# One stage of a graph network's kernel: three sums to a PSUM bank, a second set of banks, waits for a whole bank, and edge tiles read as runs of whole records from two queues

### What does this kernel compute?

```python
def _seg_mean(vals, idx, num_nodes):
    s = jax.ops.segment_sum(vals, idx, num_segments=num_nodes)
    cnt = jax.ops.segment_sum(jnp.ones((vals.shape[0],), vals.dtype), idx, num_segments=num_nodes)
    return s / jnp.maximum(cnt, 1.0)[:, None]
...
feat_in = h @ W_in.T + b_in
feat_out = h @ W_out.T + b_out
a_in = _seg_mean(feat_in[src], dst, N)
a_out = _seg_mean(feat_out[dst], src, N)
h = _gru_cell(concatenate((a_in, a_out), axis=1), h, ...)
...
messages = relu(concatenate([h[row], h[col], bond_emb]) @ W1 + b1) @ W2 + b2
h_new = segment_sum(messages * sigmoid(bond_emb @ Wa + ba), row, num_segments=N)
return h + h_new
...
x = _layernorm(x + _L0_gnn_ref(x, ...))
x = _layernorm(x + _L1_gnn_ref(x, ...))
```

### Which lines change?

- Sums by source: three and two of them lie in one bank each, and there are two sets of two banks, for even and odd steps. Sums by destination: three banks that hold three, three and two.
- VectorE and TensorE wait once for each bank instead of once for each sum, and VectorE's order is: adds of a bank by source, 0/1 matrices for the next tiles, adds of a bank by destination, and so on. The 0/1 matrices of the sums by destination are built two steps ahead instead of one.
- A partition takes its four neighbouring records of a tile as one run of 722 words (2888 bytes) instead of four pieces of 131 words (524 bytes); the run includes the 66 words between that the pieces left out.
- SyncE issues three of the five tiles of a step, ScalarE two, each with its own loads of the starts.

Matmuls, adds, gathers and their shapes stay as they are.

```diff
...
 XW = PIECES // 2
+P3W = (NB + 1) * XW + 8
 HEAD = 2
...
 
-        self.p3 = sb("p3", [P, NB + 1, XW])
-        self.p3_flat = self.p3[:, :, :].rearrange("p a b -> p (a b)")
-        self.p3_b = self.p3_flat.bitcast(BF16).rearrange("p (b d) -> p b d", d=PIECES)
+        self.p3 = sb("p3", [P, P3W])
+        self.p3_flat = self.p3[:, :]
         self.p3_x = self.p3_flat[:, 0:(NB + 1) * D].rearrange("p (b d) -> p b d", d=D)
...
                                                 c.sem("s_out_added"))
-    PAIRS, IN_BANKS, W = HALF // 2, 2, D + 1
-    GROUPS = ((0, 3), (3, QPS))
+    W = D + 1
+    GROUPS, IN_GROUPS = ((0, 3), (3, QPS)), ((0, 3), (3, 6), (6, HALF))
+    IN_BANKS, OUT_BANKS = len(IN_GROUPS), len(GROUPS)
     gath = c.part(0, DEEP * W).rearrange("p (k r) -> p k r", k=DEEP)
...
     assert top + LOOK * 2 * HALF <= RINGW
-    win = c.spare[:, 0:2 * QPS * QW * WIN].rearrange("p (j k r) -> p j k r", j=2 * QPS, k=QW)
+    top += LOOK * 2 * HALF
+    FOUR, NEAR, RUN = QW * REC, 8, QW * REC - IDS
+    first = (NB + 1) * (D + 1)
+    assert first + (NEAR - 1) * FOUR + RUN <= P3W and top + (2 * QPS - NEAR) * FOUR <= RINGW
+    near = c.p3_flat[:, first - IDS:first - IDS + NEAR * FOUR].rearrange("p (j k r) -> p j k r", j=NEAR, k=QW)
+    far = c.part(top, (2 * QPS - NEAR) * FOUR).rearrange("p (j k r) -> p j k r", k=QW, r=REC)
+    wins = lambda a, b: near[:, a:b, :, :] if b <= NEAR else far[:, a - NEAR:b - NEAR, :, :]
+    run_of = lambda j: (c.p3_flat[:, first + j * FOUR:first + j * FOUR + RUN] if j < NEAR else
+                        c.part(top + (j - NEAR) * FOUR + IDS, RUN))
     lo_out = c.small[:, 24:24 + QPS * QW]
     in_bank = [c.bank[n] for n in range(IN_BANKS)]
-    out_bank = [c.bank[IN_BANKS + n][:, 0:W] for n in range(QPS)]
+    out_bank = [[c.bank[IN_BANKS + n * OUT_BANKS + h] for h in range(OUT_BANKS)] for n in range(2)]
+    out_of = lambda g, h, j: out_bank[g % 2][h][:, (j - GROUPS[h][0]) * W:(j - GROUPS[h][0] + 1) * W]
     with nc.Block() as block:
...
             def load_windows(u, g, edges):
-                starts = slot_values(c, mybir.EngineType.SP, S_STARTS, u * QPS, QPS)
-                for h, (a, b) in enumerate(GROUPS):
-                    for j in range(a, b):
-                        sp.wait_ge(s_agg_out, u * QPS + (j + 1))
-                        sp.dma_start(win[:, g * QPS + j, :, :],
-                                     edges[bass.ds(starts[j], QUADROWS), IDS:REC].rearrange("(p k) r -> p k r", k=QW)
-                                     ).then_inc(s_win[2 * g + h], 16)
+                a, b = GROUPS[0]
+                starts = slot_values(c, mybir.EngineType.SP, S_STARTS, u * QPS + a, b - a)
+                for j, start in zip(range(a, b), starts):
+                    sp.wait_ge(s_agg_out, u * QPS + (j + 1))
+                    sp.dma_start(run_of(g * QPS + j),
+                                 edges[bass.ds(start, QUADROWS), :].rearrange("(p k) r -> p (k r)", k=QW)[:, IDS:FOUR]
+                                 ).then_inc(s_win[2 * g], 16)
 
...
                         load_windows(u, g % 2, edges)
-                        sp.wait_ge(s_agg_in, u * PAIRS + GRPS * PAIRS)
+                        sp.wait_ge(s_agg_in, u * IN_BANKS + GRPS * IN_BANKS)
                         load_ids(u + LOOK - 1, (g + LOOK - 1) % LOOK)
...
                 sp.wait_ge(s_ids[g], 16 * (QSTEPS // LOOK + (1 if g < LOOK - 1 else 0)))
+
+        @block.scalar
+        def _(act):
+            def load_windows(u, g, edges):
+                a, b = GROUPS[1]
+                starts = slot_values(c, mybir.EngineType.Activation, S_STARTS, u * QPS + a, b - a)
+                for j, start in zip(range(a, b), starts):
+                    act.wait_ge(s_agg_out, u * QPS + (j + 1))
+                    act.dma_start(run_of(g * QPS + j),
+                                  edges[bass.ds(start, QUADROWS), :].rearrange("(p k) r -> p (k r)", k=QW)[:, IDS:FOUR]
+                                  ).then_inc(s_win[2 * g + 1], 16)
+
+            for n, edges in enumerate(c.edges):
+                with act.Fori(n * (QSTEPS // 2 // 2), (n + 1) * (QSTEPS // 2 // 2)) as i:
+                    for g in range(2):
+                        load_windows(i * 2 + g, g, edges)
+            load_windows(QSTEPS, 0, c.edges[1])
 
...
                 step.link(nc.vector.tensor_tensor(
-                    lo.rearrange("p (j k) -> p j k", k=QW), win[:, g % 2 * QPS + a:g % 2 * QPS + b, :, 0],
+                    lo.rearrange("p (j k) -> p j k", k=QW), wins(g % 2 * QPS + a, g % 2 * QPS + b)[:, :, :, IDS],
                     c.blk_s[:, bass.ds(i * (LOOK * QPS) + ((g + LOOK * ahead) * QPS + a), b - a)]
...
             def add_in(u, r, blocks):
-                dve.wait_ge(s_agg_in, u * PAIRS + (GRPS * PAIRS + r + 1))
-                for k in range(2 * r, 2 * r + 2):
+                a, b = IN_GROUPS[r]
+                dve.wait_ge(s_agg_in, u * IN_BANKS + (GRPS * IN_BANKS + r + 1))
+                for k in range(a, b):
                     to = c.acc[:, bass.ds(blocks[k], 1), :].rearrange("p o d -> p (o d)")
-                    dve.wait_ge(s_acc_in, u * HALF + (k + 2 * IN_BANKS))
-                    nc.vector.tensor_tensor(to, in_bank[r % IN_BANKS][:, k % 2 * W:(k % 2 + 1) * W], to,
-                                            ALU.add).then_inc(s_acc_in, 1)
-
-            def add_out(u, j, blocks):
-                dve.wait_ge(s_agg_out, u * QPS + (2 * QPS + j + 1))
-                to = c.sum_out[:, bass.ds(blocks[HALF + j], 1), :].rearrange("p o d -> p (o d)")
-                dve.wait_ge(s_acc_out, u * QPS + (j + QPS))
-                nc.vector.tensor_tensor(to, out_bank[j], to, ALU.add).then_inc(s_acc_out, 1)
+                    dve.wait_ge(s_acc_in, u * HALF + (k + HALF))
+                    nc.vector.tensor_tensor(to, in_bank[r][:, (k - a) * W:(k - a + 1) * W], to, ALU.add).then_inc(s_acc_in, 1)
+
+            def add_out(u, g, h, blocks):
+                a, b = GROUPS[h]
+                dve.wait_ge(s_agg_out, u * QPS + (2 * QPS + b))
+                for j in range(a, b):
+                    to = c.sum_out[:, bass.ds(blocks[HALF + j], 1), :].rearrange("p o d -> p (o d)")
+                    dve.wait_ge(s_acc_out, u * QPS + (j + 2 * QPS))
+                    nc.vector.tensor_tensor(to, out_of(g, h, j), to, ALU.add).then_inc(s_acc_out, 1)
 
             prepare_in(0, 0)
+            prepare_in(0, 1)
             for h in range(2):
...
                     u, g1, ahead = i * LOOK + g, (g + 1) % LOOK, (g + 1) // LOOK
-                    prepare_in(i, g1, ahead)
                     blocks = slot_values(c, mybir.EngineType.DVE, S_BLOCKS, u * MIX, HALF + QPS)
-                    add_out(u, 0, blocks)
+                    add_out(u, g, 0, blocks)
+                    prepare_out(i, g1, 0, ahead)
                     add_in(u, 0, blocks)
-                    add_out(u, 1, blocks)
-                    add_out(u, 2, blocks)
+                    add_out(u, g, 1, blocks)
+                    prepare_out(i, g1, 1, ahead)
                     add_in(u, 1, blocks)
-                    prepare_out(i, g1, 0, ahead)
-                    add_out(u, 3, blocks)
                     add_in(u, 2, blocks)
-                    add_out(u, 4, blocks)
-                    add_in(u, 3, blocks)
-                    prepare_out(i, g1, 1, ahead)
+                    prepare_in(i, (g + 2) % LOOK, (g + 2) // LOOK)
             step.end(QSTEPS // LOOK)
-            dve.wait_ge(s_acc_in, HS + 2 * IN_BANKS)
-            dve.wait_ge(s_acc_out, QSTEPS * QPS + QPS)
+            dve.wait_ge(s_acc_in, HS + HALF)
+            dve.wait_ge(s_acc_out, QSTEPS * QPS + 2 * QPS)
 
...
                     pool.wait_ge(s_ids[g], 16 * i + 16)
-                    pool.wait_ge(s_agg_in, i * (LOOK * PAIRS) + PAIRS * (g + 1))
+                    pool.wait_ge(s_agg_in, i * (LOOK * IN_BANKS) + IN_BANKS * (g + 1))
                     pool.sem_inc(s_go, 1)
...
         def _(pe):
-            pe.sem_inc(s_agg_in, GRPS * PAIRS)
+            pe.sem_inc(s_agg_in, GRPS * IN_BANKS)
             pe.sem_inc(s_agg_out, 2 * QPS)
-            pe.sem_inc(s_acc_in, 2 * IN_BANKS)
-            pe.sem_inc(s_acc_out, QPS)
+            pe.sem_inc(s_acc_in, HALF)
+            pe.sem_inc(s_acc_out, 2 * QPS)
             pe.wait_ge(s_zero, 2)
 
-            def sum_out(u, g, j):
-                for h, (a, b) in enumerate(GROUPS):
-                    if j == a:
-                        pe.wait_ge(s_hot_out, u * 2 + (h + 1))
-                pe.wait_ge(s_acc_out, u * QPS + (j + 1))
-                for k in range(QW):
-                    last = nc.tensor.matmul(out_bank[j], hot_out[:, j * QW + k, :], win[:, g % 2 * QPS + j, k, 2:2 + W],
-                                            start=(k == 0), stop=(k == QW - 1))
-                last.then_inc(s_agg_out, 1)
+            def sum_out(u, g, h):
+                a, b = GROUPS[h]
+                pe.wait_ge(s_hot_out, u * 2 + (h + 1))
```

(30 more changed lines are left out.)

### Where does the old version spend its time?

One profiled execution on the slowest core, in us unless ns is written; L12 is line 12 of the kernel. 1 busy time (PEld: TensorE's weight loads), 2 busy tenths in 40 slices (PEclk: granted clock), 3 DMA queues, 4 the chain that ended last, 5 costly groups with the idle time before them and its releaser, 6 DMA issues. The chain is left out here.

```text
span 18677.0 us, 273184 instructions
## 1 busy us (share of the span) xinstructions
PE 10276.2 (55%) x65727; PEld 9105.8 (49%) x65728; DVE 6802.6 (36%) x21937; ACT 3233.5 (17%) x8136; POOL 9626.5 (52%) x10125
## 2 busy tenths in 40 slices
PE   3333334445545545456666668666666656665665
PEld 2333334444444444445555555555555555555555
DVE  5333333333333333335555555333333333333334
ACT  0000001111111111100000003222222222222223
POOL 4666655555655555554444441344444444444443
PEclk8555557777777776767777778777777777777777
DMA  7411122222222222234444443222222222222224
GB/s 233 149 48 47 47 52 83 83 81 84 85 82 85 83 84 82 82 99 122 125 123 122 123 123 50 65 51 51 51 51 51 54 63 51 51 51 51 51 51 66
DMA packets 2218170, 1489.22 MB, mean 80 GB/s; under 512 B 1359045, under 2 KB 2013029, under 8 KB 2216290
## 3 DMA queue, kind: packets, MB, share of 16 engines
q0 software_dynamic: 377360, 782.89, 14.9%
q1 hardware_dynamic: 1796360, 583.64, 13.8%
q10 hardware_dynamic: 44230, 120.70, 1.8%
HBM read 1114.20 MB, written 483.77 MB: 86 GB/s over the span
## 5 line engine op out<-in xcount | busy, mean ns | idle before, releaser
L1736 POOL DMA_INDIRECT p<-q_rows,small x3432 | 3243.8, 945 | 3991.8 <-ACT p L1826 2466.4
L1774 PE MATMUL bank<-ring 128*128 128x256 f32 x3432 | 1559.6, 549 | 2232.8 <-ACT ring L1815 2211.5
L1131 POOL DMA_INDIRECT ring<-in_x,ring x1664 | 1572.6, 945 | 1612.3 <-PE bank L1161 1123.2
L999 POOL DMA_INDIRECT edges_a<-ring,small x1664 | 1599.5, 961 | 1173.0 <-issue 510.0
L999 POOL DMA_INDIRECT edges_b<-ring,small x1664 | 1599.2, 961 | 1128.3 <-issue 489.3
L894 DVE CUSTOM_DVE_ANT_0 ring<-bank,ring 128x99 f32<-128x99 f32 x3328 | 667.2, 257 | 3714.8 <-remote 3301.3
L752 POOL DMA_INDIRECT ring<-in_x,ring x1664 | 1572.7, 945 | 861.7 <-issue 487.1
L916 PE MATMUL bank<-ring,after 128*128 128x99 bf16 x3328 | 571.3, 262 | 2483.8 <-DVE small L894 2170.5
L1150 PE MATMUL bank<-p,ring 128*128 128x129 f32 x8320 | 1551.7, 340 | 694.4 <-issue 500.3
L1774 PEld LDWEIGHTS bank<-ring 128*128 128x128 f32 x3432 | 778.0, 280 | 2326.1 <-issue 2324.9
L1150 PEld LDWEIGHTS bank<-p,ring 128*128 128x128 f32 x8320 | 1394.8, 251 | 764.3 <-issue 762.8
(11 more groups left out here) (273 smaller groups left out, 17623.4 us busy)
## 6 DMA issues: line engine op xcount, KB each, us to landing
p<-edges_b SPq DMA_DIRECT2D x525, 262.0 KB
p<-edges_a SPq DMA_DIRECT2D x520, 262.0 KB
ring<-bonds_by_dst SPq DMA_DIRECT2D x3344, 32.0 KB
bonds_by_dst<-in_bond ACTq DMA_DIRECT2D x5, 20625.0 KB
ring<-edges_b SPq DMA_DIRECT2D x1920, 33.0 KB
ring<-edges_a SPq DMA_DIRECT2D x1792, 33.0 KB
p<-q_rows,small POOLq DMA_INDIRECT x3432
ring<-in_x,ring POOLq DMA_INDIRECT x3328
```

Source lines behind the costliest of these rows:

```text
L999: pool.indirect_dma_start(out=c.edges[s], out_offset=bass.IndirectOffsetOnAxis(ap=pos[:, k:k + 1], axis=0), in_=rec[:, k, :], in_offset=No ...
L1131: pool.indirect_dma_start(out=gath[:, at, 0:D], out_offset=None, in_=c.ins["x"], in_offset=bass.IndirectOffsetOnAxis(ap=ids[g][:, 0, k:k + ...
L1736: pool.indirect_dma_start(out=gath[g][:, k, :], out_offset=None, in_=c.q_dram, in_offset=bass.IndirectOffsetOnAxis(ap=gidx[g][:, k:k + 1], ...
L1774: nc.tensor.matmul(x_bank[q][:, r * 2 * D:(r + 1) * 2 * D], bond_t[n][:, pair, :], wide, start=True, stop=False, skip_group_check=True)
```

### How fast was the old version?

| | value |
|---|---|
| time, median of 3 (lowest to highest) | 18862.18 us (18846.65 to 18879.01) |
| the profiled execution's own time | 18678.68 us |
| its span | 18677.0 us |
| granted TensorE clock, mean of the span | 0.725 |
| TensorE, VectorE, ScalarE, GpSimd busy, share of the span | 55%, 36%, 17%, 52% |
| the changed stage in the trace | 8155 to 11354 us |

### What did the forecast say?

The prediction took VectorE's work, halt and instruction gaps (13.1 us a step) as the limit; with 0.3 us of waits the step falls from 15.4 to about 13.4 us, 208 times, about 420 us saved: 18440 us, range 18100 to 18790.

### What happened to the run time?

Run time went down by 2.1%.

The changed kernel took 18463.07 us (median of 4, 18405.16 to 18469.77) against 18854.42 us of the kernel before beside it; the ratio is 0.9785, 95% interval 0.9772 to 0.9799. From its first to its last instruction the changed stage took 2820.0 us instead of 3218.5 us, 13.56 instead of 15.47 us for each of 208 steps. These 398.5 us are the gain (18854.42 - 18463.07 = 391 us).

What follows compares the result with a forecast made beforehand.

Steps and rivals of the forecast that it cites:

- a loop of waits, not throughput, sets the step: Changed stage, 208 steps of 15.4 us: no engine is full (TensorE 9.9, VectorE 7.8, GpSimd 7.6 us), so waits set the step.
- the bank wait of TensorE: TensorE waits 2.2 us a step for VectorE's adds to free a bank of sums by destination; the new banks remove it.
- the limit that remains: VectorE after the change: 7.8 us of work, 4.8 us of halt and waits between instructions, 13.1 us a step.
- 4.8 us of halt: VectorE stands still 4.8 us a step before an add of the sums by source; expected to stay.
- half a microsecond between instructions: Estimated gap between VectorE's instructions, counted in its 13.1 us a step.
- a floor of 9.9 us: GpSimd's eight gathers a step at 0.94 + 0.30 us each, taken as lower than VectorE's limit.
- the forecast's sum: VectorE's 13.1 us plus 0.3: step from 15.4 to about 13.4 us, saving 2.0 us 208 times, about 420 us.
- 0.3 us of further waits: Added to VectorE's 13.1 us a step for waits on TensorE that remain.
- a delay behind the tile traffic: VectorE's halt ends 0.9 us after five tiles landed; probably instructions or table values are held up behind their burst.
- the tile part: Tile loads: a quarter of the packets but 262 KB growing to about 361, so little gain; two queues worth nothing countable.
- credit for the second set of banks by source: Second set of banks and third bank by destination together take away TensorE's 2.2 us a step.
- The way to end slower: 38% more tile bytes lengthen burst and halts by 1 us a step, about 19070 us; chance of slower 0.09.

### Why the time came out as forecast, and which steps behind it did not

**The main cause.** The kernel became 2.15% faster (18854 to 18463 us, ratio 0.9785) because TensorE's last sums by destination no longer wait for VectorE's adds of their own step. In the kernel before, eight sums went in pairs through two PSUM banks, so the last pair needed a bank that VectorE had just emptied. GpSimd's next eight gathers wait for these sums. With three banks the wait between two runs of gathers fell from 5.6 to 3.5 us, and the step from 15.47 to 13.56 us, 208 times. With two banks put back alone, and all the rest as changed, the kernel took 18811 us beside 18812 us of the kernel before, and the wait was 5.5 us again. So the third bank is needed for the whole gain; whether it would have been enough with VectorE's old order and a wait for each sum is not shown, and with the new order two banks cost TensorE more (6.5 us of waiting a step) than they did before (some 2 us).

**Right: a loop of waits, not throughput, sets the step, and the bank wait of TensorE goes.** The forecast took 2.2 us a step off for that wait. The waits of the changed kernel no longer have it, and with the new banks, waits and order but the old tiles the step fell by 1.51 us, of 1.91 us for the whole change.

**Wrong: which loop it is.** The forecast named VectorE as the limit that remains, 7.8 us of work, 4.8 us of halt and half a microsecond between instructions, 13.1 us in all, and set GpSimd aside with a floor of 9.9 us. But GpSimd's gathers are part of what sets the step. With half of them left out, and all matmuls, adds and tiles kept, the step fell from 13.56 to 10.23 us; with 10 of 28 matmuls left out it fell only to 12.71 us. This is not a ring of waits that the program states: the gathers run four steps ahead, and the sums began 29 us or more after their rows had landed. What ties the two is that TensorE's last sums and VectorE's adds mostly go on only after a run of gathers (2.0 us after it in the median of the changed kernel), and that the next run waits for sums. (The 9.9 us of a run and the 3.5 us of wait make 13.4 us, but a run and the wait behind it make a step in any kernel, so this sum proves nothing.)

That the forecast's sum came out at nearly the measured step is chance. Its half microsecond between instructions and 0.3 us of further waits have no row behind them. In the changed kernel VectorE was busy 8.0 us a step, stood still 3.7 us in the halt and 1.9 us elsewhere: the halt was 1.1 us shorter than forecast and the rest 1.1 us longer. The waits were also divided by 208 steps, though the 3100 us they were read in hold only 200, so the halt before was 4.9 us and TensorE's wait 2.3 us a step.

**Wrong: what holds VectorE up.** The forecast took the halt to end 0.9 us after five tiles issued together had landed, and read it as a delay behind the tile traffic. The row that it took for the landing (7.55 us from 9511.61) holds the five issues, one after another; the last packet of these tiles ended at 9520.47, after the halt was over at 9520.10. The traces tie the halt to the gathers instead. In the changed kernel VectorE stood still at the end of the last gather of a step, for over 1 us in all, in 198 of 208 runs of gathers, and went on 1.94 to 2.05 us later in the middle eight tenths of them; the last packet of a tile had ended 5.2 us (median) before. With half of the gathers it stood still so at that moment in 3 of 208, under more traffic (209 against 177 GB/s). But the gathers alone do not make the halt: with all eight kept and 10 of 28 matmuls left out it was there in 86 of 208, and in the kernel before, where it was there in 192, it ended 0.5 to 2.4 us after the last gather in the middle eight tenths. Why TensorE's finished sums reach VectorE and GpSimd only after a run of eight gathers stays open; no run here separates the gathers' instructions from the transfers that they start.

The Trainium skill (SBUF — State Buffer, section "SBUF: two separate sides") says that DMA traffic and engine work don't slow each other. As far as it speaks of single instructions the traces agree: an add of the sums by destination takes 292 ns (median) at 123 GB/s before and at 181 GB/s after. What is held up here is when an instruction may start.

**Mis-sized: the tile part.** The forecast counted nothing for the second queue and little for fewer packets. With the tile part alone on the kernel before, the ratio was 0.9936 (0.9913 to 0.9959) and a step 0.57 us shorter; on top of the banks it was worth 13.96 - 13.56 = 0.40 us a step. The transfers of the tiles take about as much of the DMA engines as ever. Tile queues in 2500 us of the stage (packets, MB, share of 16 engines), with the changed banks and the old tiles, and below with the new ones:

```profile
q1 hardware_dynamic: 509472, 247.05, 38.2%
```

```profile
q1 hardware_dynamic: 108880, 211.23, 23.7%
q10 hardware_dynamic: 54432, 139.76, 17.3%
```

Pieces of 524 bytes ran at 247.05 MB / (0.382 x 2500 us) = 259 GB/s, runs of 2888 bytes at 350.99 MB / (0.410 x 2500 us) = 342 GB/s, so the extra 38% of bytes were nearly paid for by the rate. The Trainium skill (DMA: Bandwidth & Descriptors, table "Specifications") gives 512 bytes as the smallest transfer for line rate; 524 bytes are above it, and with runs of 2888 bytes, from two queues instead of one, the measured rate still rose by a third, so here the measurement decides. What did get shorter is the stretch behind the last gather: GpSimd's wait is 4.0 us with the old tiles and 3.5 us with the new ones. Whether the longer runs or the second queue raised the rate and shortened the wait was not tried apart.

**Wrong: credit for the second set of banks by source.** The forecast gave TensorE's 2.2 us to that set and the third bank together. With one set instead of two the stage took 2818.5 us beside 2820.0 us: the second set gave no time. The sums by source wait for VectorE's next 0/1 matrix anyway (456 us in 2500 us of the changed kernel), and VectorE builds it only after it has added the sums that the matrix before belongs to.

**The way to end slower did not come.** It was a longer burst from 38% more bytes, 1 us a step; the rate rose by a third, and the tiles' share of the DMA engines only from 38.2% to 41.0%.

### What carries over to other kernels?

When no engine is full, write down who waits for whom from one use of a buffer to the next, and take out first the wait of a product for an add of its own step; here one more PSUM bank did that. But such a list is not complete. By it GpSimd, busy little over half of the time and four steps ahead, could not have held anybody up, and yet leaving out half of its gathers shortened the step more than leaving out a third of the matmuls. A sum that comes out right proves little about its terms: leave out half of one engine's work at a time, also of one that seems to have slack, and see which halving moves the step.

### What did the runs show of the hardware that was not expected?

- A run of eight gathers can go with a halt of engines that share no buffer with it at that moment. In the changed kernel VectorE went on 1.99 us (median) after the end of the last gather as the profile shows it, 0.74 us after the last packet of its rows; with tiles of 524-byte pieces from one queue and the rest as changed it was 2.31 us and 1.07 us. With ten of 28 matmuls left out the halt was there in fewer than half of the steps.
- TensorE's granted clock went up as the step got shorter: 0.73 at 15.47 us a step, 0.76 at 13.56 us and 0.90 at 10.23 us, between its levels of 1.2 and 2.4 GHz, with busy time for the same 11648 matmul records 2063, 1901 and 1557 us. So with the same matmuls a shorter wait elsewhere came with less matmul time. It does not follow the step's length alone: with ten of 28 matmuls left out it was 0.74 at 12.71 us.
